# Routing steps that add their rows on TensorE, a query normalise on ScalarE, and counts a tile sooner

## The chip, the cores and the metric

One core of a Trainium2 chip runs the whole program. The metric is device time in microseconds (us) of one execution. The engines are named as in the profile: PE (TensorE), DVE (VectorE), ACT (ScalarE), POOL (GpSimd), and SP, which only starts DMAs here.

## The reference

The input `x` holds 16 tiles of 128 rows and 256 columns, `ctx` has the same shape. Four residual steps follow each other:

```python
x = x + tanh(g_xattn[0]) * attention(layernorm(x), ctx)      # 16 tiles, softmax over the rows
x = x + tanh(g_ffn[0])   * sparse_ffn(layernorm(x))          # top-k threshold on 1024 hidden units
x = x + tanh(g_xattn[1]) * conv_mix(ctx, ctx, layernorm(x))  # per head: long convolution of k*v, times q
x = x + tanh(g_ffn[1])   * moe(layernorm(x))                 # 64 experts, top 6, and a shared expert
```

In `sparse_ffn`, weights are ternary (-1, 0, 1 by a cut at half the mean magnitude), and of the 1024 hidden units of a row only the 102 largest are kept, so a threshold per row has to be found. In `conv_mix`, the result is linear in the query `q`: `out[j] = sum over i of conv(k_i * v_j) * q_i`.

## The kernel before, in words

Each engine has an instruction stream written by hand; semaphores order them. Most loops run over 16 tiles `b`, a few tiles unrolled at both ends and a hardware loop of pairs of tiles between. The routing and convolution run over `NPAIR` = 8 pairs.

**First blocks** (0 to about 134 us). Per tile DVE normalises the query, PE makes the scores, ACT the exponentials (L1101), PE the mix, DVE adds the rows (`add1`), `norm_h` (L1406 to L1411) normalises into `hs`, PE turns it (L783), ACT evacuates it as `hTs` (`evac_h`, L1109), PE expands it to 1024 columns (L792), and DVE keeps that in `z` (`keep_z`, L1419; its buffer shows as `Z`). A stage is two tiles behind its producer or four: block `b` takes tile `b` for the scores, `b - 2` for `norm_h` and `evac_h`, `b - 4` for `keep_z`. To find the threshold ACT counts the elements above a point, with a Sign pass over 128x1024 and an accumulated sum: `first_count(t)`, then a small step for a better point, then `second_count(t)` (all L1129 and L1138). DVE also makes the ternary weights: `out_weight_sums` (L1368, sum of magnitudes), PE a ones matmul over them, `weight_scale`, and `ternary` in two passes (L1373, L1374). For the output weights that happens at b = 16 and 17.

**Threshold** (about 134 to 200 us). DVE brackets the threshold from the counts (it starts at L1508), masks and takes maxima tile by tile; ACT counts beside it and then verifies; between verifications it copies convolutions (`keep_conv`) of the even heads out of PSUM.

**Second blocks** (200 to 294 us). DVE makes the sparse hidden rows `hh` (L1592), PE turns them (L859), ACT evacuates them, PE projects (L868), DVE adds and normalises (L1597 to L1603, statistics L1325 to L1328, each waiting for the one before), POOL makes 1/sqrt with a power (L618, twice a tile), DVE makes the query of the third step (`query3`, L1610), PE turns it and ACT stores it (`evac_q`).

**Routing** (294 to 478 us). Eight steps of two tiles. DVE multiplies the query and the convolved products (L1644 to L1650) and adds halves (`four`, L1654) into `quarters`; PE turns and adds four of these into PSUM `x3p` (`x3_turn`, L900); DVE adds it to `X` times the gate (`x3_add`, L1661) and takes statistics; POOL takes a power (`pow_pair`, L685); ACT normalises (L1218); PE turns the rows (`r_turns`, L910) and multiplies by the gate weights (`logits`); DVE picks six of 64 experts; PE counts the rows ahead of each (`ranks`, L929 to L932); DVE turns ranks into slots (from L1711 to L1719), and POOL scatters the 256 rows to their slots with 12 indirect DMAs (L688). Beside this runs the shared expert: `shared_up` (L943, three parts c = 0, 1, 2), SiLU on ACT, DVE's `shared_hidden` (L1724), `shared_down` (L954), and PE makes the odd heads' convolution for the next step. SP loads odd heads' products, even heads' convolved products (`load_even`, L448 to L450) and rows of `X` (`load_xh`).

PE's order in one routing step is this, and the even loads stand behind the odd ones in SP's:

```python
x3_turn(u)
...
    shared_up(w, 2)
...
    conv_odd(v_)
...
    shared_down(w)
r_turns(u)
logits(u)
shared_up(u, 0)
shared_up(u, 1)
ranks(u)
```

**Experts and tail** (478 us to the end). PE multiplies the scattered rows by the experts' weights; rows are gathered and added back.

## Time and profile before

| | |
|---|---|
| time, three runs | 804.15 us median (801.52 to 804.51) |
| the profiled execution | 802.15 us |
| its span in the trace | 800.4 us |
| busy, share of the span | PE 82%, DVE 62%, POOL 54%, ACT 35% |

The busy shares are means over stages of different kinds, so a stage must be read by itself. In the rows below times are microseconds from the start of the span; a row of the timeline gives the start, the length, engine, line, operation, output and inputs, how many instructions are taken together, and in brackets the idle time before it and what ended it.

### The profile page before, as it was taken

The page shows a single profiled execution, that of the slowest core. Times are in us where ns is not written, and L with a number is a line of the kernel's source. Part 1 is how long each engine was busy: PE and PEld are TensorE (multiplying, and loading weights), DVE is VectorE, ACT ScalarE, POOL GpSimd, SP SyncE. Part 2 cuts the span into 40 slices and gives each one's busy share as a digit, 9 for nine tenths or more (in the row PEclk, how much of TensorE's full clock was granted, in tenths as well). Part 3 has the DMA queues.
Part 4 walks back from the last instruction along what each step waited for, and adds up shares of the span by engine and source line. Part 5 has one row for each costly group of instructions (what it writes and reads, how often), then busy time and mean ns, then how long its engine had stood idle before and what let it go on. Part 6 is the DMA issues. An engine that isn't in the chain of part 4 may idle for free.

```text
span 800.4 us, 11867 instructions
## 1 busy us (share of the span) xinstructions
PE 652.5 (82%) x3036; PEld 492.8 (62%) x3036; DVE 494.1 (62%) x1622; ACT 278.4 (35%) x617; POOL 434.5 (54%) x449
## 2 busy tenths in 40 slices
PE   3698984763998866999897669999999999999930
PEld 2354541442887745777676458888878888888720
DVE  3887775898587777788885515444344433444432
ACT  2126667774232311343345222333323332333200
POOL 2577886130222210577777615666666777666752
PEclk9699999798899987999999779999999999999975
DMA  6447655478587925454446268999999999999687
GB/s 229 122 136 239 204 169 175 167 266 294 202 298 271 363 95 208 164 184 176 176 169 216 104 217 207 231 254 249 253 230 236 254 246 246 229 251 223 93 176 229
DMA packets 94692, 169.08 MB, mean 211 GB/s; under 512 B 10944, under 2 KB 60032, under 8 KB 94656
## 3 DMA queue, kind: packets, MB, share of 16 engines
q1 hardware_dynamic: 70368, 137.05, 50.7%
q0 software_dynamic: 23424, 30.70, 20.8%
q10 hardware_dynamic: 864, 0.93, 0.3%
q8 instruction: 13, 0.21, 0.1%
q14 instruction: 23, 0.19, 0.1%
HBM read 94.30 MB, written 74.33 MB: 211 GB/s over the span
## 4 chain that ended last, share of the span: by engine, by line
PE 58%; DVE 19%; issue 9%; DMA 6%; ACT 3%; POOL 3%; DVEq 1%; POOLq 0%; SPq 0%; ACTq 0%
PE psum L1014 13%; PE psum L1027 7%; PE psum L1018 7%; PE psum L792 6%; PE psum L1032 4%; PE psum L943 4%; PE psum L1002 4%; PE psum L868 3%; DVE hh L1527 2%; PE psum L954 2%; DMA acc<-hh,toki 2%; POOL xs_rows L688 2%; PE psum L764 2%; PE psum L774 2%; DVE hh L1592 1%
## 5 line engine op out<-in xcount | busy, mean ns | idle before, releaser
L725 POOL DMA_INDIRECT acc<-hh,toki x128 | 198.4, 1550 | 100.2 <-DVE hh L1839 55.9
L1839 DVE TENSOR_SCALAR hh<-psum,wtok 128x256 f32<-128x256 f32 x128 | 56.0, 479 | 154.2 <-DMA acc<-hh,toki 108.7
L1014 PE MATMUL psum<-qT,Z 128*128 128x256 f32 x512 | 122.4, 382 | 2.9 <-DVE hh L1829 2.9
L688 POOL DMA_INDIRECT xs_rows<-Z,slot x96 | 96.1, 1001 | 44.2 <-issue 26.1
L1014 PEld LDWEIGHTS psum<-qT,Z 128*128 128x128 f32 x512 | 93.1, 192 | 14.0 <-issue 3.8
L618 POOL TENSOR_TENSOR rstd<-mv,neghalf 128x1 f32<-128x1 f32 (+1 forms) x48 | 30.4, 634 | 101.5 <-DVE mv L1328 101.5
L1262 ACT ACTIVATE qT<-psum 128x512 f32<-128x512 f32 x64 | 38.2, 598 | 101.9 <-PE psum L1002 100.0
L792 PE MATMUL psum<-wt,hTs 128*128 128x512 f32 x128 | 62.1, 630 | 8.2 <-ACT hTs L1109 8.2
L1018 PE MATMUL psum<-qT,Z 128*112 128x256 f32 x256 | 65.7, 379 | 0.0
L1027 PE MATMUL psum<-Z,hh 128*128 128x256 f32 x256 | 60.6, 379 | 1.2 <-DVE hh L1829 1.2
L868 PE MATMUL psum<-wt,hh 128*128 128x256 f32 x256 | 59.2, 385 | 0.0
L1027 PEld LDWEIGHTS psum<-Z,hh 128*128 128x128 f32 x256 | 48.6, 190 | 8.5 <-DVE hh L1829 1.6
L868 PEld LDWEIGHTS psum<-wt,hh 128*128 128x128 f32 x256 | 48.4, 194 | 6.2
L1268 ACT ACTIVATE H<-psum 128x256 f32<-128x256 f32 x64 | 24.6, 384 | 77.7 <-PE psum L1014 75.4
L1018 PEld LDWEIGHTS psum<-qT,Z 128*112 128x112 f32 x256 | 45.3, 177 | 9.1
L943 PE MATMUL psum<-qT,wt 128*128 128x256 f32 (+1 forms) x192 | 49.1, 409 | 1.1 <-DVE H L1724 1.1
L792 PEld LDWEIGHTS psum<-wt,hTs 128*128 128x128 f32 x128 | 24.1, 198 | 36.6 <-issue 31.8
L1002 PE MATMUL psum<-ident,Z 128*128 128x128 f32 x256 | 40.9, 284 | 6.9 <-DMA Z<-xs_rows 6.9
L1002 PEld LDWEIGHTS psum<-ident,Z 128*128 128x128 f32 x256 | 30.2, 144 | 21.2 <-issue 16.9
L943 PEld LDWEIGHTS psum<-qT,wt 128*128 128x128 f32 (+1 forms) x192 | 36.3, 196 | 9.4 <-DVE H L1724 2.8
L1129 ACT ACTIVATE hh<-Z,thr 128x1024 bf16<-128x1024 f32 x32 | 36.6, 1143 | 0.5
L1032 PE MATMUL psum<-wt,hh 48*128 48x256 f32 x256 | 36.3, 402 | 0.0
(312 smaller groups left out, 1223.8 us busy)
## 6 DMA issues: line engine op xcount, KB each, us to landing
Z<-in_wexp SPq DMA_DIRECT2D x66, 496.0 KB, 4.3
xs_rows<-fill SPq DMA_DIRECT2D x64, 272.0 KB, 3.1
Z<-xs_rows SPq DMA_DIRECT2D x64, 272.0 KB, 5.0
kv_rows<-Z SPq DMA_DIRECT2D x12, 688.0 KB, 3.8
kvb<-kv_rows SPq DMA_DIRECT2D x8, 688.0 KB, 5.4
Z<-co_rows SPq DMA_DIRECT2D x8, 688.0 KB, 6.0
Z<-kv_rows SPq DMA_DIRECT2D x8, 688.0 KB, 4.7
acc<-fill SPq DMA_DIRECT2D x4, 1024.0 KB, 8.6
```

Source lines behind the costliest of these rows:

```text
L688: pool.indirect_dma_start(out=xs_rows[:, :], out_offset=bass.IndirectOffsetOnAxis(ap=slot[:, t, k:k + 1], axis=0), in_=H[:, t, :], in_offs ...
L725: pool.indirect_dma_start(out=acc[s % 2][:, :], out_offset=bass.IndirectOffsetOnAxis(ap=toki[:, g, j:j + 1], axis=0), in_=y_sb[:, s, j, :] ...
L792: m = pe.matmul(psum[:, 4 + 2 * par + c, :], hTs[:, par, k, :], wsyn[:, k, c * 512:(c + 1) * 512], start=(k == 0), stop=(k == 1))
L868: m = pe.matmul(psum[:, par, 0:D], hidT[:, par, c * P:(c + 1) * P], wout[:, c, :], start=(c == 0), stop=(c == 7))
L943: m = pe.matmul(s_up[c][0:fw, g * CAP:(g + 1) * CAP], wsgu_sb[:, k, g * FSH + f0:g * FSH + f0 + fw], xTs[:, w, k, :], start=(k == 0), stop ...
L1002: m = pe.transpose(pT[par][:, k * CAP + j * P:k * CAP + (j + 1) * P], xs_sb[:, s, j, k * P:(k + 1) * P], ident[:, :])
L1014: m = pe.matmul(pA[par][:, g * CAP:(g + 1) * CAP], wgu_sb[:, s, k, g * P:(g + 1) * P], xT[:, par, k, :], start=(k == 0), stop=(k == 1))
L1018: m = pe.matmul(pC[par][0:GU - 2 * P, 0:CAP], wgu_sb[:, s, k, 2 * P:GU], xT[:, par, k, :], start=(k == 0), stop=(k == 1))
L1027: pe.matmul(pY[q][:, j * D:(j + 1) * D], hid0[:, q, j * P:(j + 1) * P], wd0_sb[:, s + q, :], start=(j == 0), stop=False, skip_group_check= ...
L1032: m = pe.matmul(pY[q][:, j * D:(j + 1) * D], hid1[r, q, j * P:(j + 1) * P], wd1_sb[r, s + q, :], start=False, stop=True, skip_group_check= ...
L1262: act.activation(xT[:, par], pT[par][:, :].rearrange("p (k c) -> p k c", k=2), ACT.Copy).then_inc(xT_ready, 1)
L1839: m = dve.tensor_scalar(y_sb[:, s, j, :], pY[par][:, j * D:(j + 1) * D], wtok[:, g, j:j + 1], None, ALU.mult)
```

## The change

It does seven things:

- SP starts each even load before the odd load of the same step.
- The query normalise of the third step moves from DVE to ACT, which computes `x * rstd + shift`; POOL makes the shift with a multiplication and a subtraction after its power.
- The gate is multiplied into the queries when ACT stores them (the result is linear in the query).
- In a routing step PE first adds the rows `X` to the accumulator, by two matmuls with the identity, before it waits for `quarters`, and the turned quarters accumulate on top. ACT copies the sum back to `X` (`keep_rows`); DVE's `x3_add` is gone.
- In the first routing step PE does `ranks` before `shared_up`.
- ACT's counts run a tile sooner, and in blocks 16 and 17 ahead of `evac_h`.
- DVE's work on the output weights moves: the sums to block 14, the first sign pass to block 16, the second to the end of block 17 behind `norm_h`. ACT's `keep_conv(7)` moves behind all verifications, DVE's `counts()` behind the last maximum.

```diff
             for i in range(1, NPAIR):
+                sp.wait_ge(prod_done, 2 * i - 1)
+                load_even(i)
                 sp.wait_ge(conv_done, NPAIR + i)
                 load_odd(i)
-                sp.wait_ge(prod_done, 2 * i - 1)
-                load_even(i)
...
                     pow_tile(b - 1, var4_ready, rstd4_ready)
+                    pool.wait_ge(rstd4_ready, 3 * b - 2)
+                    alone(pool, "pool")
+                    pool.tensor_tensor(shift[:, bass.ds(b - 1, 1)], mv[:, b - 1, 0:1], rstd[:, bass.ds(b - 1, 1)], ALU.mult).then_inc(rstd4_ready, 1)
+                    pool.wait_ge(rstd4_ready, 3 * b - 1)
+                    alone(pool, "pool")
+                    pool.tensor_tensor(shift[:, bass.ds(b - 1, 1)], eps2[:, 0:1], shift[:, bass.ds(b - 1, 1)], ALU.subtract).then_inc(rstd4_ready, 1)
...
             def x3_turn(n):
-                pe.wait_ge(o3_ready, 2 * n + 2)
...
+                pe.wait_ge(x_in[n // 2], 32)
+                for q in range(2):
+                    pe.matmul(x3p[:, q * D:(q + 1) * D], ident[:, :], X[:, 2 * n + q, :],
+                              start=(q == 0), stop=False, skip_group_check=True)
+                pe.wait_ge(o3_ready, 2 * n + 2)
...
-                                          start=(s_ == 0), stop=(s_ == 3), is_transpose=True)
+                                          start=False, stop=(s_ == 3), is_transpose=True, skip_group_check=True)
...
                 logits(u)
+                if u == 0:
+                    ranks(u)
                 shared_up(u, 0)
                 shared_up(u, 1)
-                ranks(u)
+                if u:
+                    ranks(u)
...
+            for b in range(NT + 4):
+                if b in (NT, NT + 1):
+                    ahead(b)
+                    first_blocks(b, b % 2)
+                else:
+                    first_blocks(b, b % 2)
...
+                    ahead(b)
...
-                if t % 2 and t // 2 < NPAIR - 1:
+                if t % 2 and t // 2 < NPAIR - 2:
                     keep_conv(1 + t // 2)
+            keep_conv(NPAIR - 1)
...
+            def query3(b, par):
+                act.wait_ge(rstd4_ready, 3 * b + 3)
...
+                act.activation(hs[:, par, :], X[:, b, :], ACT.Identity, bias=shift[:, bass.ds(b, 1)],
+                               scale=rstd[:, bass.ds(b, 1)]).then_inc(hs_ready, 1)
...
-                act.activation(qx[:, :, b, :, 3:3 + HD], q, ACT.Copy)
+                act.activation(qx[:, :, b, :, 3:3 + HD], q, ACT.Identity, scale=tg[:, 2:3])
...
                 if there(b + 1):
                     evac_hidden(b + 1, 1 - par)
+                if there(b - 2):
+                    query3(b - 2, par)
                 if there(b - 3):
                     evac_q(b - 3, 1 - par)
...
+            def keep_rows(u):
+                act.wait_ge(o3T_done, u + 1)
+                act.activation(X[:, 2 * u:2 * u + 2, :], x3p[:, :].rearrange("p (t d) -> p t d", t=2), ACT.Copy).then_inc(x3_done, 1)
+
             def normalise(u):
+                act.wait_ge(x3_done, u + 1)
                 act.wait_ge(shift_ready, u + 1)
...
             for u in range(NPAIR):
+                keep_rows(u)
                 if u >= 1:
                     shared_silu(u - 1, 2)
...
-                if early == NT:
-                    out_weight_sums()
+                if early == NT - 2:
+                    out_weight_sums()
+                if early == NT:
+                    weight_scale(1, psum[:, 1, 0:1])
+                    below_cut(1)
                 if early == NT + 1:
-                    weight_scale(1, psum[:, 1, 0:1])
-                    ternary(1)
-                if there(b - 2):
-                    norm_h(b - 2, par)
+                    above_cut(1)
...
-            def x3_add(n):
-                dve.wait_ge(x_in[n // 2], 32)
-                dve.wait_ge(o3T_done, n + 1)
-                for q in range(2):
-                    t = 2 * n + q
-                    dve.scalar_tensor_tensor(X[:, t, :], x3p[:, q * D:(q + 1) * D], tg[:, 2:3], X[:, t, :], ALU.mult, ALU.add).then_inc(x3_done, 1)
```

The counts are one block sooner in this function of ACT; `below_cut` and `above_cut` are the two passes of `ternary`, and in block 17 `norm_h` stands at the head of DVE's block, in the others it stays where it was relative to the adds:

```python
def ahead(b):
    if b == 4:
        act.wait_ge(wabs_ready, 1)
        act.wait_ge(thr_ready, 1)
    if b >= 4:
        first_count(b - 4)
    if b >= 5:
        second_count(b - 5)
```

## Rows read from the trace of the kernel before

**Rows 1.** Windows: engines' busy us and instructions, PE's granted clock, DMA share, GB/s.

```profile
core 0: us, PE busy (x) PEld busy (x) DVE busy (x) ACT busy (x) POOL busy (x), PEclk, DMA share, GB/s
220.00:276.00 56.00, 50.11 (x270) 42.00 (x270) 45.35 (x114) 17.22 (x40) 12.28 (x21) 1.00 0.86 313
350.00:367.00 17.00, 15.23 (x83) 11.95 (x82) 15.08 (x57) 7.30 (x16) 12.84 (x14) 1.00 0.53 189
```

**Rows 2.** Timeline, end of the first blocks, DVE and ACT.

```profile
119.07 2.27 DVE L1368 TENSOR_REDUCE wabs<-kvb 128x1 f32<-128x2048 f32 x1
...
123.33 1.49 DVE L1373 TENSOR_SCALAR wt<-kvb,wneg 128x2048 f32<-128x2048 f32 x1
...
127.42 0.81 DVE L1411 TENSOR_SCALAR hs<-X,mv,rstd 128x256 f32<-128x256 f32 x1
...
128.76 0.38 ACT L1109 ACTIVATE hTs<-psum 128x256 f32<-128x256 f32 x1 [3.50 <-PE psum L783]
...
132.94 1.28 DVE L1419 SCALAR_TENSOR_TENSOR Z<-psum,wsc,bsyn_b 128x1024 f32<-128x1024 f32 x1 [3.51 <-PE psum L792]
...
137.10 1.13 ACT L1129 ACTIVATE hh<-Z,thr 128x1024 bf16<-128x1024 f32 x1
...
141.53 0.18 DVE L1508 TENSOR_SCALAR cnt<-cnt 128x16 f32<-128x16 f32 x1 [1.34 <-ACT hh L1129]
```

**Rows 3.** Timeline, second blocks: a power, a turn, two makings of `hh`.

```profile
216.73 1.42 POOL L618 TENSOR_TENSOR rstd<-mv,neghalf 128x1 f32<-128x1 f32 x1 [1.39 <-DVE mv L1328]
...
222.83 1.09 PE L859 MATMUL psum<-ident,hh 128*128 128x128 f32 x8 [0.26 <-DVE hh L1592]
...
253.79 1.28 DVE L1592 SCALAR_TENSOR_TENSOR hh<-Z,thr 128x1024 f32 x1
...
265.08 1.28 DVE L1592 SCALAR_TENSOR_TENSOR hh<-Z,thr 128x1024 f32 x1
```

**Rows 4.** Last query normalise (timeline); groups: busy us, mean ns, idle before.

```profile
292.95 0.41 DVE L1610 TENSOR_SCALAR hs<-X,mv,rstd 128x256 f32<-128x256 f32 x1 [0.44 <-POOL rstd L618]
...
L1218 ACT ACTIVATE Z<-X,shift,rstd 128x256 f32<-128x256 f32 x16 | 8.7, 592 | 54.9 <-DVE shift L1680 54.9
...
L626 POOL TENSOR_TENSOR Z<-ctxH_s 128x128 f32<-128x128 f32 x12 | 5.8, 484 | 0.0
...
L1262 ACT ACTIVATE qT<-psum 128x512 f32<-128x512 f32 x64 | 38.2, 598 | 101.9 <-PE psum L1002 100.0
```

**Rows 5.** Timeline, first routing step.

```profile
297.81 1.23 DVE L1654 TENSOR_TENSOR hh<-Z 128x1024 f32<-128x1024 f32 x1
...
300.71 0.38 SPq L450 DMA_DIRECT2D Z<-co_rows  x1
...
306.01 0.43 DVE L1644 TENSOR_TENSOR Z<-Z 128x256 f32<-128x256 f32 x1 [1.87 <-DMA Z<-co_rows]
...
310.03 0.87 DVE L1661 SCALAR_TENSOR_TENSOR X<-psum,tg,X 128x256 f32<-128x256 f32 x2
...
314.63 0.66 PE L910 MATMUL psum<-ident,Z 128*128 128x128 f32 x4 [2.94 <-ACT Z L1218]
...
317.74 5.93 PE L943 MATMUL psum<-qT,wt 128*128 128x256 f32 x16
...
323.85 0.19 DVE L1711 TENSOR_TENSOR msum<-mask 128x64 bf16<-128x64 bf16 x1 [2.32 <-PE psum L932]
```

**Rows 6.** Timeline, steady routing steps: PE and POOL.

```profile
349.14 2.86 PE L954 MATMUL psum<-wsd_sb,H 128*128 128x256 f32 x12 [0.91 <-DVE H L1724]
...
354.07 3.67 PE L943 MATMUL psum<-qT,wt 128*128 128x256 f32 x16
...
359.74 0.96 POOL L688 DMA_INDIRECT xs_rows<-Z,slot  x1 [0.56 <-DVE slot L1719]
...
363.61 1.36 POOL L688 DMA_INDIRECT xs_rows<-Z,slot  x1 [0.30 <-issue]
...
366.57 0.72 POOL L685 TENSOR_TENSOR rstd<-mv,neghalf 128x2 f32<-128x2 f32 x1 [0.35 <-DVE mv L1675]
...
417.31 2.86 PE L954 MATMUL psum<-wsd_sb,H 128*128 128x256 f32 x12 [0.91 <-DVE H L1724]
```

More of the change, by code:

```diff
@@ L798, in first_blocks @@
                     pe.wait_ge(w_ready, 1)
-                if type(b) is int and b == NT + 1:
+                if type(b) is int and b == NT:
                     pe.wait_ge(attn_ready, NT)
@@ L950, in shared_down @@
                 pe.wait_ge(shid_ready, 3 * w + 3)
-                pe.wait_ge(x3_done, min(2 * w + 4, NT))
+                pe.wait_ge(x3_done, min(w + 2, NPAIR))
                 for j in range(2):
@@ L1141, in second_count @@
                 ahead_count(2 * t + 2 if t < NT - 1 else 2 * NT - 1, t, thr_2, cnt_2)
-            for b in range(NT + 5):
-                first_blocks(b, b % 2)
-                if b == 0:
-                    act.wait_ge(wraw_in, 16)
-                    act.activation(hidden[:, :, :], wraw[0], ACT.Abs, accum_out=wabs[:, 0:1]).then_inc(wabs_ready, 1)
-                if b == 5:
+            def ahead(b):
+                if b == 4:
                     act.wait_ge(wabs_ready, 1)
                     act.wait_ge(thr_ready, 1)
+                if b >= 4:
+                    first_count(b - 4)
                 if b >= 5:
-                    first_count(b - 5)
-                if b >= 6:
-                    second_count(b - 6)
+                    second_count(b - 5)
[5 more added lines that the diff above has]
+                    first_blocks(b, b % 2)
+                    if b == 0:
+                        act.wait_ge(wraw_in, 16)
+                        act.activation(hidden[:, :, :], wraw[0], ACT.Abs, accum_out=wabs[:, 0:1]).then_inc(wabs_ready, 1)
+                    ahead(b)
             second_count(NT - 1)
@@ L1193, in evac_hidden @@
                                ACT.Copy).then_inc(hidT_ready, 1)
+            def query3(b, par):
+                act.wait_ge(rstd4_ready, 3 * b + 3)
+                if later(b):
+                    act.wait_ge(qT_full, b - 1)
+                act.activation(hs[:, par, :], X[:, b, :], ACT.Identity, bias=shift[:, bass.ds(b, 1)],
+                               scale=rstd[:, bass.ds(b, 1)]).then_inc(hs_ready, 1)
             def evac_q(b, par):
@@ L1197, in evac_q @@
                 q = psum[:, 6 + par, 0:D].rearrange("p (l h j) -> p l h j", l=2, j=HD)
-                act.activation(qx[:, :, b, :, 3:3 + HD], q, ACT.Copy)
-                act.activation(qx[:, :, b, :, 0:3], q[:, :, :, HD - 3:HD], ACT.Copy)
-                act.activation(qx[:, :, b, :, 3 + HD:WIDE], q[:, :, :, 0:3], ACT.Copy).then_inc(qT_ready, 1)
+                act.activation(qx[:, :, b, :, 3:3 + HD], q, ACT.Identity, scale=tg[:, 2:3])
+                act.activation(qx[:, :, b, :, 0:3], q[:, :, :, HD - 3:HD], ACT.Identity, scale=tg[:, 2:3])
+                act.activation(qx[:, :, b, :, 3 + HD:WIDE], q[:, :, :, 0:3], ACT.Identity, scale=tg[:, 2:3]).then_inc(qT_ready, 1)
             def second_block(b, par):
@@ L1370, in ternary, with below_cut, above_cut @@
             def ternary(w):
-                raw, signs = wraw[w], wt[:, 2 * w:2 * w + 2, :]
-                link(dve.tensor_scalar(signs, raw, wneg[:, w:w + 1], None, ALU.is_lt))
-                dve.scalar_tensor_tensor(signs, raw, wcut[:, w:w + 1], signs, ALU.is_gt, ALU.subtract).then_inc(w_ready, 1)
+                below_cut(w)
+                above_cut(w)
+            def below_cut(w):
+                link(dve.tensor_scalar(wt[:, 2 * w:2 * w + 2, :], wraw[w], wneg[:, w:w + 1], None, ALU.is_lt))
+            def above_cut(w):
+                signs = wt[:, 2 * w:2 * w + 2, :]
+                dve.scalar_tensor_tensor(signs, wraw[w], wcut[:, w:w + 1], signs, ALU.is_gt, ALU.subtract).then_inc(w_ready, 1)
             def query(b, par):
@@ L1428, in first_blocks @@
                     input_moments(early - 2)
+                if early == NT + 1:
+                    norm_h(b - 2, par)
                 if there(b):
@@ L1446, in first_blocks @@
                     first_point()
+                if there(b - 2) and early != NT + 1:
+                    norm_h(b - 2, par)
+                if early == NT - 2:
+                    out_weight_sums()
                 if early == NT:
-                    out_weight_sums()
+                    weight_scale(1, psum[:, 1, 0:1])
+                    below_cut(1)
                 if early == NT + 1:
-                    weight_scale(1, psum[:, 1, 0:1])
-                    ternary(1)
-                if there(b - 2):
-                    norm_h(b - 2, par)
+                    above_cut(1)
             def dve_pipeline(first, last, per, body):
@@ L1548, in _ @@
                     mask_tile(t + 1)
-                if t == NT - 2:
-                    counts()
                 dve.wait_ge(masked, t + 1)
@@ L1553, in _ @@
                 dve.max(m9[:, t, 1:9], hh[:, t % 4, :]).then_inc(max_done, 1)
+            counts()
             dve.wait_ge(max_done, NT)
@@ L1604, in add2 @@
                 moments(X[:, b, :], b, var4_ready)
-            def query3(b, par):
-                dve.wait_ge(rstd4_ready, b + 1)
-                if later(b):
-                    dve.wait_ge(qT_full, b - 1)
-                dve.tensor_scalar(hs[:, par, :], X[:, b, :], mv[:, b, 0:1], rstd[:, bass.ds(b, 1)], ALU.subtract, ALU.mult).then_inc(hs_ready, 1)
             def second_block(b, par):
@@ L1618, in second_block @@
                     add2(b - 1)
-                if there(b - 2):
-                    query3(b - 2, par)
             dve_pipeline(-2, NT + 1, 14, second_block)
@@ L1744, in _ @@
                 if u >= 0:
-                    x3_add(u)
                     x3_stats(u)
```

4 lines of the change are left out of this document (2 added, 2 removed).

## The prediction

> **What bounds the kernel now.** I read the page by 40 slices first, to split the span into stages, then the windows of two stages, then the timeline at each place that the diff touches. The experts after 478 us are set by PE and the diff has nothing in them, so I looked only at what stands ahead of them. The windows [rows 1] give the next clue. In the second blocks PE is busy for 50.11 of 56 us and in a routing step for 15.23 of 17, both at full clock: each stage has a tenth or so of PE's time to give and no more. In neither is DVE, ACT or POOL busier than PE, so what fills the rest must be chains that close from step to step.
>
> At the end of the first blocks [rows 2] the chain is DVE's. A reduction of 2.27 us and two sign passes of the output weights, up to 127.42, stand ahead of the last normalised rows. These go by PE's turn to ACT (128.76, idle 3.50 for it), PE's expansion and DVE's last keep at 132.94. ACT then counts from 137.10 in three passes, and DVE, waiting 1.34 for them, starts its bracket at 141.53.
>
> In the second blocks [rows 3] two makings of `hh` two tiles apart start at 253.79 and 265.08: 5.65 us a tile. PE waits for that making (0.26 at 222.83), so DVE's order sets the pace: of its 114 instructions in the window, eleven a tile, many are links that wait for the one before.
>
> The first routing step [rows 5] has PE idle 2.94 us before it turns the rows at 314.63. A steady step [rows 6] takes (417.31 - 349.14) / 4 = 17.04 us from one shared down product to the next, each after a wait of 0.91 for DVE. POOL is nearly as full: 12.84 busy in twelve scatters and a power, with 0.30 of issue ahead of a scatter that waits for nothing.
>
> **The change part by part.** The sum is made against the profiled execution, 802.15 us, which is 2.00 under the median of the runs, 804.15.
>
> *End of the first blocks.* Three edits act here: sums at block 14, one sign pass later, counts a tile sooner. Ahead of the last normalise the 2.27 us reduction goes, and the second sign pass, 127.42 - 123.33 - 1.49 = 2.60. It could start at 127.42 - 4.87 = 122.55 [rows 2]. ACT's new order takes some of it back. In the last two blocks a first and a second count stand ahead of the evacuation of the turned rows. The three last passes of before take 141.53 - 137.10 = 4.43, hence 3 x 1.13 and about 0.52 for each of two small steps; a pair is 1.13 + 0.52 + 1.13 = 2.78. The pair of block 17 waits for the keep of tile 13, which DVE does right after the normalise: 122.55 + 0.81 + 1.28 = 124.6, plus 2.78 is 127.4. From the start of the evacuation to the last keep is 132.94 - 128.76 = 4.18, so that keep starts at 131.6 and ends at 132.9. The last first count, at 137.10 before, starts there: 4.2 sooner, and the same three passes follow it. I take 4.1. At most 4.87 can come out, if the counts hold nothing up. At least 0.7, if the moved reduction is paid whole at block 14 and one pass more of 1.13 falls on ACT's chain: 4.1 - 2.27 - 1.13. Moving one of ACT's convolution copies behind the checks, and DVE's counts behind the last maximum, I cost at nothing: ACT has idle time there, and without it a copy of this kind would be about a pass, 1.13.
>
> *Second blocks.* DVE loses one instruction of 0.41 a tile [rows 4]. What is late next is PE, idle for 5.89 of 56 us [rows 1], or 0.59 a tile. In the looped eight tiles I take 0.43 (the instruction and its gap): 3.4. In the three unrolled ones ahead PE has but 0.26 to give: 0.8. Together 4.2; bounds 2 (half comes back as other gaps) and 11 x 0.5 = 5.5. The instruction now runs on ACT at 592 ns, the price of ACT's same form [rows 4]; ACT is busy for 17.22 of 56 us, which hides it, and without that cover it would cost its 0.59 a tile. POOL gets a multiplication and a subtraction of 128x1 a tile. No row has one. The nearest is a 128x128 at 484 ns [rows 4]; the bounds are 0.1 and 0.63 each, I take 0.35. POOL is busy for 12.28 of 56, so in the loop this hides too. Queued behind the two new waits is only the next tile's power, for which DVE waits.
>
> The POOL power took 1.42 at 216.73 [rows 3] and one of twice the columns 0.72 at 366.57 [rows 6], so something holds POOL at times. The Trainium skill, SBUF — State Buffer, section "Who interferes with whom", says that a VectorE instruction with two SBUF inputs and a GpSimd instruction reading SBUF lock a shared port pair, and whoever comes first holds it for the whole instruction. By that every one of four POOL instructions a tile could wait out a `hh` making; the trace shows one that took 1.42. The sum stays at 4.2, since ACT and POOL idle most of the time there; the other outcome is the second rival, which has its own row.
>
> At the end of the second blocks nothing hides the new chain: DVE waited 0.44 for POOL's power at 292.95 and then took 0.41 [rows 4]. Now two POOL instructions (0.7) and 0.59 on ACT stand there for the 0.41, and DVE is there sooner by its two last normalises, 0.82, of which I count 0.66, as neighbours overlap. That is 0.2, and with a hand-over more 0.4 later; by the bounds of POOL's price 0.1 sooner to 1.0 later.
>
> *First routing step.* SP put the second even load out at 300.71, behind an odd one that waits for a convolution; now it goes when the first product is done, about 298.2, where the sum of products at 297.81 begins [rows 5]. DVE's wait of 1.87 at 306.01 then goes. The two adds that start at 310.03 (0.87) go too, and ACT copies 128x512 from PSUM instead, 0.60 [rows 4], on the same chain. The first turn of rows, at 314.63, comes 1.87 + 0.87 - 0.60 = 2.1 sooner, at 312.5. The accumulation matmuls run while PE waits there and cost nothing; without that cover they would be 0.46 (below).
>
> Then ranks before the shared up products. Before, these ran for 5.93 at 317.74, soon after PE's idle time, to 323.67; the same 16 take 3.67 at 354.07, where the granted clock was 1.00 [rows 1, 6]. And DVE, whose mask had been made meanwhile, waited 2.32 at 323.85 for the ranks [rows 5]. After, PE is through with the logits at 312.5 + (317.74 - 314.63) = 315.6, waits for the mask about as long as DVE had waited, 2.3, and starts the shared products at 317.9. It ends them at 321.6 if they take 3.67, 2.1 sooner, or at 323.8 if they take 5.93 again, and PE has idled here too, 0.1 later. DVE loses its wait of 2.32, and where DVE sets the second step, that counts in addition. So after the 0.4 from above: 2.1 + 2.32 - 0.4 = 4.0 at most, -0.1 - 0.4 = -0.5 at least. I take the middle, 1.7. The scatters of the first step start sooner, but the last one is set by the steps behind.
>
> *Steady steps.* PE adds two 128x256 matmuls a step, 2 x 3.67 / 16 = 0.46 [rows 6], in the time in which it waits for the quarters or in its stream. DVE loses 0.87 [rows 5], so the 0.91 that PE waited for it goes. PE alone: 15.23 + 0.46 and the other waits, 17.00 - 15.23 - 0.91 = 0.86, make 16.55. POOL's loop is as tight: it waited 0.35 for the power's input and 0.56 for a slot [rows 6], so 17.04 - 0.35 - (0 to 0.56) = 16.1 to 16.7. I take 16.55, 0.49 less, in five steps that repeat: 2.5; bounds 1.5 (0.3 a step) and 3. ACT's copy a step, 0.60, hides in ACT's 9.7 idle [rows 1]. The last step and what follows, twelve scatters and the experts, I leave as they are.
>
> The sum is 4.1 + 4.2 + 1.7 + 2.5 = 12.5: 802.15 - 12.5 = 789.65 from the profiled execution, 791.65 from the median. I take 790.5.
>
> **The rivals.** First: ACT's counts and the moved reduction eat the gain at the end of the first blocks. For it: in the last blocks ACT is in the chain from PE to PE [rows 2]. Against: it idled 3.50 there. It leaves 0.7 of 4.1: 790.5 + 3.4 = 793.9.
>
> Second: POOL or PE sets the second blocks, and nothing is gained there. If each of four POOL instructions a tile takes 1.42 as at 216.73 [rows 3], they sum to 5.7, and the tile stays at 5.65. For it: DVE makes `hh` now just when POOL begins. Against: the shorter power. 790.5 + 4.2 = 794.7.
>
> Third, on the other side: POOL's scatters stretch. One took 1.36 where most took 0.96 [rows 6], and DVE and ACT now work at other moments of the step. POOL has no slack to speak of, so each 0.40 counts. Of 96 scatters it takes 12.5 / 0.40 = 31 to eat the gain, which is where it decides, and 45 to be slower: 790.5 + 18 = 808.5. With 60 it is 814.5. For it: the row. Against: it is the long one of its step.
>
> Fourth, better: PE stays at full clock in the first step (4.0), 0.6 a step (3.0), and the two stages before give 4.87 and 5.5. That is 17.4, so 785.6.
>
> Fifth: two parts don't do what they say. The even load arrives as late as before, and the steps stay at 17.04 because POOL set them: 790.5 + 1.7 + 2.5 = 794.7. For it: POOL's issue gaps of 0.30 are untouched. Against: POOL waited 0.91 a step for DVE.
>
> **How the numbers follow.** Forecast 0.50, first rival 0.11, second 0.11, fifth 0.08, fourth 0.08, third 0.06, and two or three of the first, second and fifth together 0.06, which is 798 to 802. About 0.5% can be told from no change here: 800.1 to 808.2. Of the forecast and the single rivals only the third passes 800; the pile of rivals comes to about there, and I add 0.02 for it. Faster 0.86, same 0.08, slower 0.06. The forecast's own range is 787 to 794. The range for 8 in 10, 784 to 798, leaves out the third and the pile, 0.12, and a few hundredths at each end.
>
> **What would show it.** Right: the last first count at about 133, the `hh` makings 5.2 apart, the first turn of rows 2 sooner after the start of the stage, the shared down products 16.5 apart with no wait on DVE before them, POOL's waits for slots gone. Wrong: the evacuation that was at 128.76 standing behind counts for longer than 3 us; POOL instructions of 1.4 one after the other; ranks of the first step behind more than 3 us of PE's idle time and shared products still near 5.9; scatters mostly above 1.2.

## The result and the profile after

The changed kernel takes 793.35 us (median of nine runs, 792.3 to 795.65) against 803.22 (ten runs): ratio 0.9881, interval 0.9863 to 0.9898. The forecast was 790.5 with 784 to 798, so the time lies inside, and the gain is 9.9 where 12.5 were worked out. The profiled execution has a span of 790.3 against 800.4, 10.1 less. This is where those went, by the start of the same piece of work in both traces:

| start of | before | after | gained up to here | in this stage | forecast |
|---|---|---|---|---|---|
| eleventh keep (DVE) | 105.80 | 105.27 | 0.53 | 0.5 | 0 |
| last first count (ACT) | 137.10 | 132.34 | 4.76 | 4.2 | 4.1 |
| second bracket (DVE) | 141.53 | 138.61 | 2.92 | -1.8 | 0 |
| first making of hidden rows | 198.90 | 195.81 | 3.09 | 0.2 | 0 |
| fourth making of hidden rows | 210.12 | 206.12 | 4.00 | 0.9 | 0 |
| last making of hidden rows | 276.39 | 268.99 | 7.40 | 3.4 | 4.2 |
| first product of queries | 294.93 | 288.14 | 6.79 | -0.6 | -0.4 |
| scatters of step 1 (counted from 0) | 342.69 | 333.76 | 8.93 | 2.1 | 2.1 |
| scatters of step 6 | 427.90 | 416.85 | 11.05 | 2.1 | 2.5 |
| first down product of the second pair of experts | 488.82 | 479.88 | 8.94 | -2.1 | 0 |
| end | 800.4 | 790.3 | 10.1 | 1.2 | 0 |

The eleventh keep (`keep_z` of the eleventh tile; first line before, second after) is the last one ahead of DVE's moved work, so the end of the first blocks is measured from there. The half microsecond ahead of it need not be the change's: in a second profile of the kernel before (last experiment) this keep starts at 104.81.

```profile
105.80 1.27 DVE L1419 SCALAR_TENSOR_TENSOR Z<-psum,wsc,bsyn_b 128x1024 f32<-128x1024 f32 x1
105.27 1.27 DVE L1461 SCALAR_TENSOR_TENSOR Z<-psum,wsc,bsyn_b 128x1024 f32<-128x1024 f32 x1
```

At the end of the first blocks these are rows of DVE, ACT and POOL (start, length, engine, line, and in brackets the idle time and what ended it):

```profile
123.64 2.83 DVE L1416 SCALAR_TENSOR_TENSOR wt<-kvb,wcut,wt 128x2048 f32<-128x2048 f32 x1
131.02 1.28 DVE L1461 SCALAR_TENSOR_TENSOR Z<-psum,wsc,bsyn_b 128x1024 f32<-128x1024 f32 x1 [3.11 <-PE psum L798]
136.53 0.18 DVE L1551 TENSOR_SCALAR cnt<-cnt 128x16 f32<-128x16 f32 x1 [4.22 <-DMA kv_rows<-qT]
138.61 0.17 DVE L1554 TENSOR_SCALAR cnt<-cnt 128x16 f32<-128x16 f32 x1
...
132.34 1.15 ACT L1142 ACTIVATE hh<-Z,thr 128x1024 bf16<-128x1024 f32 x1 [1.60 <-DVE Z L1461]
...
123.64 4.15 POOL L625 TENSOR_TENSOR qT<-ctxH_s 128x288 f32<-128x288 f32 x3
...
130.14 2.09 POOL L625 TENSOR_TENSOR qT<-ctxH_s 128x288 f32<-128x288 f32 x3
```

The last keep (131.02) and the last first count (132.34) are 1.9 and 4.8 sooner than their rows of before [rows 2], or 1.4 and 4.2 from the eleventh keep. But DVE then idles 4.22, and no longer for ACT: it waits until POOL's products of the last head are stored. The row at 141.53 before was the second of two brackets; the first had run under ACT's counts, at 138.46. Now the first starts at 136.53, and the second, two us of DVE's own work later, at 138.61. So 1.8 of what the counts had gained is lost.

The second blocks, with the PE work at their start:

```profile
197.15 3.67 PE L865 MATMUL psum<-ident,hh 128*128 128x128 f32 x16 [4.12 <-DVE hh L1637]
200.62 3.96 PE L874 MATMUL psum<-wt,hh 128*128 128x256 f32 x16
...
242.42 1.28 DVE L1637 SCALAR_TENSOR_TENSOR hh<-Z,thr 128x1024 f32 x1 [0.51 <-issue]
247.62 1.28 DVE L1637 SCALAR_TENSOR_TENSOR hh<-Z,thr 128x1024 f32 x1
258.30 1.28 DVE L1637 SCALAR_TENSOR_TENSOR hh<-Z,thr 128x1024 f32 x1
...
247.97 1.35 POOL L618 TENSOR_TENSOR rstd<-mv,neghalf 128x1 f32 x1 [1.68 <-DVE mv L1364]
253.64 0.80 POOL L677 TENSOR_TENSOR shift<-mv,rstd  x1 [0.27 <-POOL rstd L618]
```

From 247.62 to 258.30 two tiles take 10.68, or 5.34 a tile, against 5.65 [rows 3]. DVE has the same order less one instruction, PE still waits for its `hh`, and every second tile the loop's own turn stands open as 0.51 of issue; before, two waits of issue in the same pair of tiles were about as long together (0.20 at 242.09 and 0.27 at 248.06). The chain that hands the stage over to the routing is longer:

```profile
285.48 0.19 POOL L680 TENSOR_TENSOR shift<-eps,shift 128x1 f32<-128x1 f32 x1 [0.18 <-POOL shift L677]
...
285.70 0.60 ACT L1220 ACTIVATE hs<-X,shift,rstd 128x256 f32<-128x256 f32 x1 [0.49 <-POOL shift L680]
...
288.14 0.43 DVE L1681 TENSOR_TENSOR Z<-Z 128x256 f32<-128x256 f32 x1 [3.65 <-ACT Z L1228]
```

DVE waits 3.65 there for the last stored queries, where before it waited 0.44 for the power [rows 4] and, behind the last normalise, 1.30 ahead of this product.

The first routing step, of SP's queue, DVE, ACT, PE and POOL:

```profile
291.01 0.32 SPq L450 DMA_DIRECT2D Z<-co_rows  x1
...
296.59 0.42 DVE L1681 TENSOR_TENSOR Z<-Z 128x256 f32<-128x256 f32 x1
...
299.83 0.60 ACT L1247 ACTIVATE X<-psum 128x512 f32<-128x512 f32 x1 [11.78 <-PE psum L910]
...
304.58 0.66 PE L920 MATMUL psum<-ident,Z 128*128 128x128 f32 x4 [1.01 <-ACT Z L1253]
309.70 0.24 PE L939 MATMUL psum<-mask,tri 128*128 128x64 bf16 x1 [2.66 <-DVE mask L1726]
309.96 5.67 PE L953 MATMUL psum<-qT,wt 128*128 128x256 f32 x16
...
333.76 0.96 POOL L694 DMA_INDIRECT xs_rows<-Z,slot  x1 [1.60 <-DVE slot L1749]
```

The even load goes out 2.87 after the products begin (5.78 before, 300.71 against 294.93 [rows 5]), and the wait of 1.87 at the third product is gone. PE idles 2.66 for the mask, and the shared products behind it take 5.67, nearly as long as the 5.93 of before.

A steady step in the same view, and its windows (PE, weight loads, DVE, ACT and POOL busy, then PE's granted clock, DMA share, GB/s):

```profile
350.37 0.96 POOL L694 DMA_INDIRECT xs_rows<-Z,slot  x1 [0.54 <-DVE slot L1749]
...
356.25 2.76 PE L964 MATMUL psum<-wsd_sb,H 128*128 128x256 f32 x12
361.33 3.67 PE L953 MATMUL psum<-qT,wt 128*128 128x256 f32 x16
364.98 1.11 PE L903 MATMUL psum<-X,ident 128*128 128x256 f32 x4
...
366.99 0.95 POOL L694 DMA_INDIRECT xs_rows<-Z,slot  x1 [0.55 <-DVE slot L1749]
```

```profile
212.00:268.00 56.00, 51.63 (x284) 44.09 (x282) 44.78 (x110) 24.83 (x52) 25.34 (x44) 1.00 0.87 315
350.00:367.00 17.00, 16.28 (x91) 13.14 (x90) 14.57 (x58) 7.89 (x17) 12.81 (x14) 1.00 0.55 189
```

The shared down product no longer waits for DVE (0.91 before [rows 6]), and the step is 366.99 - 350.37 = 16.62. PE is busy for 16.28 of 17, against 15.23 [rows 1], and POOL still waits 0.54 for its slots: PE is the bound now.

### The profile page after: what moved, and what is told of

Read it like the earlier page. It is cut to its first block, busy times and chain, and to the rows that moved or that the text cites. A ratio compares the mean times of both kernels' runs of the same rounds, so it can differ in the third digit from the quotient of the medians.

```text
span 790.3 us, 12013 instructions
## 1 busy us (share of the span) xinstructions
PE 649.8 (82%) x3068; PEld 495.2 (63%) x3068; DVE 483.0 (61%) x1590; ACT 293.4 (37%) x641; POOL 446.0 (56%) x481
## 4 chain that ended last, share of the span: by engine, by line
PE 64%; DVE 13%; issue 7%; DMA 7%; POOL 4%; ACT 2%; DVEq 1%; SPq 1%; POOLq 0%; ACTq 0%
PE psum L1027 13%; PE psum L1040 7%; PE psum L1031 7%; PE psum L798 5%; PE psum L953 5%; PE psum L874 5%; PE psum L1045 4%; PE psum L1015 4%; DVE hh L1573 2%; PE psum L964 2%; POOL xs_rows L694 2%; DMA acc<-hh,toki 2%; PE psum L910 2%; PE psum L770 2%; PE psum L865 2%
## 5 line engine op out<-in xcount | busy, mean ns | idle before, releaser
L618 POOL TENSOR_TENSOR rstd<-mv,neghalf 128x1 f32<-128x1 f32 (+1 forms) x48 | 36.6, 763 | 75.8 <-DVE mv L1364 75.8
```

## The experiments

Each kernel is the changed one with the edit shown, except the last. Besides their times, four stage lengths of their profiles are compared, since these repeat to about 0.1 where nothing in them was touched (the first step to 0.8, and 63.58 in the last line is an exception), while whole runs of one kernel spread over 2 to 10 us. The bracket is measured from the eleventh keep, the last hidden rows from the fourth making (the third in the expectations); "first step" is from the first product of queries to the scatters of step 1.

| kernel | ratio to before, interval | eleventh keep to second bracket | fourth to last hidden rows | first step | steady step |
|---|---|---|---|---|---|
| before (its second profile) | | 35.73 (35.73) | 66.27 (66.22) | 47.76 (46.94) | 17.04 (17.03) |
| changed | 0.9881, 0.9863-0.9898 | 33.34 | 62.87 | 45.62 | 16.62 |
| ranks behind | 0.9853, 0.9808-0.9899 | 33.34 | 62.82 | 41.72 | 16.61 |
| store's wait behind | 0.9878, 0.9832-0.9924 | 31.54 | 62.83 | 45.96 | 16.61 |
| query on DVE | 0.9919, 0.9886-0.9953 | 33.39 | 67.01 | 45.45 | 16.61 |
| rows on DVE | 0.9919, 0.9891-0.9947 | 33.39 | 62.88 | 47.33 | 17.04 |
| counts late | 0.9909, 0.9881-0.9936 | 33.29 | 62.85 | 45.76 | 16.63 |
| even load late | 0.9939, 0.9915-0.9964 | 33.43 | 62.87 | 50.09 | 16.62 |
| DVE's order back | 0.9926, 0.9899-0.9954 | 34.50 | 63.58 | 45.51 | 16.62 |

**Ranks behind.**

```diff
-                if u == 0:
-                    ranks(u)
                 shared_up(u, 0)
                 shared_up(u, 1)
-                if u:
-                    ranks(u)
+                ranks(u)
```

> The changed kernel, but in the first routing step ranks stand behind both shared_up parts again, as before the change. Theory: ranks first makes PE sit idle for the mask (2.66 us at 309.70 in the changed kernel), and shared_up behind it still takes 5.67; with ranks behind, shared_up starts 2.9 sooner, the first slots come some 3 later, and the second step's slots 1 to 2.5 sooner: 1 to 2.5 us faster than the changed kernel as a whole. Rival: the early scatters of the first step are what lets POOL start the second step in time; then the second step's first scatter comes 1 to 3 later and the whole is slower by as much.

PE and POOL in the first step of this kernel:

```profile
306.79 3.67 PE L953 MATMUL psum<-qT,wt 128*128 128x256 f32 x16
310.30 0.19 PE L939 MATMUL psum<-mask,tri 128*128 128x64 bf16 x1
...
312.92 1.25 POOL L694 DMA_INDIRECT xs_rows<-Z,slot  x1 [9.85 <-DVE slot L1746]
329.53 0.96 POOL L694 DMA_INDIRECT xs_rows<-Z,slot  x1 [0.53 <-DVE slot L1746]
```

From the first product of queries the first slots come 0.8 later, not 3, and step 1's scatters 3.9 sooner. PE had no wait for the mask, and the shared products ran in 3.67. The three further kernels with ranks behind (below) have first slots 2.7 to 3.3 later and first steps of 43.6 to 44.2; the changed kernel and the five others with ranks first and nothing else of this step touched have 45.5 to 46.0. So ranks first costs 1.2 to 4.2. How much goes with PE's clock: the shared products took 3.67 at a granted clock of 1.00 here, and in those three 4.70 (at 0.77) and twice 5.36 (at 0.67), where the changed kernel has 5.67 (at 0.64). In the whole time, 790.84, the interval and that of the changed kernel overlap. PE in the kernel with four extra matmuls:

```profile
306.40 5.36 PE L955 MATMUL psum<-qT,wt 128*128 128x256 f32 x16
```

**The store's wait behind the first bracket.**

```diff
-            for a in range(2):
-                dve.wait_ge(kvq_out[a], 16 * ((NH - EARLY_HEADS) // 2))
...
             bracket(thr, True)
+            for a in range(2):
+                dve.wait_ge(kvq_out[a], 16 * ((NH - EARLY_HEADS) // 2))
```

> The changed kernel, but DVE waits for the store of the last head's products behind its first bracket, not ahead of it. Theory: in the changed kernel DVE waited 4.22 us for that store (to 136.53) although the first counts it brackets were there at 133.5, so the first bracket (2.1 us), which before ran under ACT's last counts, fell behind them. Moved, the mask loop starts 1.9 sooner, and the whole is 1.5 to 2 us faster than the changed kernel. Rival: the last count of ACT, done at 136.7, sets the start anyway, and nothing changes (within 0.3 at the mask loop).

```profile
134.37 0.17 DVE L1549 TENSOR_SCALAR cnt<-cnt 128x16 f32<-128x16 f32 x1 [1.41 <-ACT hh L1142]
137.47 0.36 DVE L1554 TENSOR_SCALAR cnt<-cnt 128x16 f32<-128x16 f32 x1 [1.43 <-ACT hh L1142]
...
199.71 4.52 PE L874 MATMUL psum<-wt,hh 128*128 128x256 f32 x16
```

Both brackets now wait for ACT. The eleventh keep starts at 105.93 in this profile, and from there the second bracket comes 1.8 sooner: the store was the wait, and of the size expected. Of that, 1.6 is still there at the first hidden rows (194.90), 1.0 at the fourth making (205.77) and 0.7 at the scatters of step 1 (333.70). PE started its turns 1.6 sooner, but its first projection took 4.52 where it took 3.96, and 3.62 at full clock. The whole is not 1.5 to 2 faster, as expected, but the same (793.05 against 793.35).

**Query on DVE; rows on DVE.** Two parts undone: the query goes from ACT back to DVE, without POOL's two instructions, and the rows from PE and ACT back to DVE, with the gate.

```diff
-                if there(b - 2):
-                    query3(b - 2, par)
...
+                if there(b - 2):
+                    query3(b - 2, par)
```

> The changed kernel, but the query normalise of the third step on DVE again, without POOL's two instructions a tile; the gate stays in the queries. Theory: the 4.3 us that the second blocks gained come from this move alone; they go back to 11.3 a pair of tiles from 10.7, and the end of the stage gives 0.6 to 0.9 back: 3 to 4 us slower than the changed kernel. Rival: the second blocks gained because PE met other DMA traffic or another order, and the move costs at its end what it saves: within 1 us of the changed kernel.

```diff
-                keep_rows(u)
...
-                    pe.matmul(x3p[:, q * D:(q + 1) * D], ident[:, :], X[:, 2 * n + q, :],
-                              start=(q == 0), stop=False, skip_group_check=True)
...
+                    x3_add(u)
```

> The changed kernel, but the rows are added on DVE with the gate again (no accumulating matmuls with the identity, no copy of the sum on ACT, plain copies of the queries). Theory: the step of 16.62 us goes back to 17.04 in five steps (2.1), with 0.9 at the first and 0.3 to 0.5 given back where the queries are copied faster: 2 to 3 us slower than the changed kernel. Rival: POOL's scatters set the step and the two matmuls cost PE 0.46 of it: no more than 0.5 slower.

The query put back lengthens the second blocks from 62.87 to 67.01, 0.7 more than before had; the hand-over gives 0.35 back. The rows put back bring the step to 17.04 again and the first step to 47.33. POOL in that kernel:

```profile
352.10 0.96 POOL L694 DMA_INDIRECT xs_rows<-Z,slot  x1 [0.56 <-DVE slot L1746]
...
369.14 0.96 POOL L694 DMA_INDIRECT xs_rows<-Z,slot  x1 [0.55 <-DVE slot L1746]
```

The first step is 1.7 longer where 0.9 was expected. Both rivals fall, and each part does what the forecast said of it, with other sizes.

**Counts late; DVE's order back.** The end of the first blocks in two halves.

```diff
...
+            for b in range(NT + 5):
+                first_blocks(b, b % 2)
...
                 if b >= 5:
-                    second_count(b - 5)
-
-            for b in range(NT + 4):
-                if b in (NT, NT + 1):
-                    ahead(b)
-                    first_blocks(b, b % 2)
...
+                    first_count(b - 5)
+                if b >= 6:
+                    second_count(b - 6)
```

> The changed kernel, but ACT's counts run a tile later again and nowhere ahead of the evacuation of the turned rows; DVE keeps its new order. Theory: most of the 5.0 us at the end of the first blocks come from DVE's order; without the sooner counts ACT has eight passes of about 1.4 left when the last rows are evacuated near 126, so DVE's second bracket comes 1 to 2 later than 138.61, and the whole is 1 to 2 slower. Rival: the sooner counts are the larger part, then it is 3 or more later.

```diff
...
-                if early == NT + 1:
-                    norm_h(b - 2, par)
...
-                if there(b - 2) and early != NT + 1:
+                if early == NT:
+                    out_weight_sums()
+                if early == NT + 1:
+                    weight_scale(1, psum[:, 1, 0:1])
+                    ternary(1)
+                if there(b - 2):
                     norm_h(b - 2, par)
-                if early == NT - 2:
-                    out_weight_sums()
-                if early == NT:
-                    weight_scale(1, psum[:, 1, 0:1])
-                    below_cut(1)
-                if early == NT + 1:
-                    above_cut(1)
```

> The changed kernel, but DVE's work on the output weights stands in blocks 16 and 17 again, all of it ahead of the last normalised rows; ACT's counts stay a tile sooner and ahead of the evacuations. Theory: DVE's order brings what the end of the first blocks gained; without it the last keep starts 4 to 5 later than 131.02, the second bracket 3 to 5 later than 138.61, and the whole is 3 to 5 slower. Rival: the store of the last products, which landed at 136.5 in any case, hides most of it: 1 to 2 later at the second bracket.

DVE with its order back, the last keep and both brackets:

```profile
134.08 1.28 DVE L1461 SCALAR_TENSOR_TENSOR Z<-psum,wsc,bsyn_b 128x1024 f32<-128x1024 f32 x1 [5.11 <-PE psum L798]
137.17 0.18 DVE L1547 TENSOR_SCALAR cnt<-cnt 128x16 f32<-128x16 f32 x1 [1.80 <-DMA kv_rows<-qT]
139.85 0.23 DVE L1550 TENSOR_SCALAR cnt<-cnt 128x16 f32<-128x16 f32 x1 [0.69 <-ACT hh L1142]
```

Both expectations missed at the bracket. All from the eleventh keep: with late counts the last keep (129.45) is 1.2 sooner still and ACT's last pass 1.6 later, but the store's wait ends at the same time (136.24), and the second bracket comes at the same time. So at the bracket the sooner counts are worth nothing as the kernel stands. With DVE's order back the last keep is 3.0 later but the bracket only 1.2: the rival, the store, is right. Each half alone gets within 1.2 of the whole. The kernel with DVE's order back took 796.52, 3 longer than the changed one; what goes beyond the 1.2 lies in later stages, which the edit does not touch.

**Even load late.**

```diff
-                sp.wait_ge(prod_done, 2 * i - 1)
-                load_even(i)
                 sp.wait_ge(conv_done, NPAIR + i)
                 load_odd(i)
+                sp.wait_ge(prod_done, 2 * i - 1)
+                load_even(i)
```

> The changed kernel, but each even load stands behind the odd load again. Theory: only the first routing step sees it: DVE waits some 1.9 to 2.9 for the second even load, the first slots come 2 to 2.5 later than 312.47, the steps stay at 16.62, and 1 to 2 remain at the end. Rival: the load is hidden by the sum of products in every step and nothing moves (within 0.5 at the first slots).

```profile
301.08 0.43 DVE L1681 TENSOR_TENSOR Z<-Z 128x256 f32<-128x256 f32 x1 [3.08 <-DMA Z<-co_rows]
```

The wait is 3.08, and the first step 50.09, 4.5 longer: twice what was expected. The rest of it is PE: it idles 4.16 ahead of the turned rows in place of 1.01, and the logits then take 1.97 and not 1.10, the shared products 5.54.

**Extra matmuls.** Products with the identity that nobody reads, in PE's waiting time. First 13 ahead of the second blocks, five of them ahead of the verdict's product (a ones matmul over the result of the verification); then these with three other edits (ranks behind, the store's wait behind, eight extra ones ahead of the third expert); then only four, behind the verdict's product, with ranks behind; and beside it ranks behind and the store's wait without any.

```diff
             pe.matmul(psum[:, 0, 0:1], onesf[:, :], bad[:, :], start=True, stop=True).then_inc(ones_done, 1)
+            for _ in range(4):
+                pe.matmul(psum[:, 2, 0:D], ident[:, :], wout[:, 0, :], start=True, stop=True)
```

> The changed kernel with 13 extra matmuls of 128x256 on PE whose results nobody reads, five ahead of the product that sums the verdict and eight behind it, in the time in which PE waits for the first hidden rows. Theory: the second blocks start at the lower clock because PE sat idle; kept busy, the first 16 turns take near 2 us and not 3.67, the third making of hidden rows comes 1.5 to 2 sooner against the first, and that stays to the end. Rival: the turns are bound by something else (the DMA traffic of that stretch), and the distance stays at 10.3.

> The changed kernel with ranks behind shared_up in the first step, the store's wait behind the first bracket, the 13 extra matmuls ahead of the second blocks, and eight more ahead of the third expert's product. Theory: 4.2 from the first routing step, 1.0 from the bracket that the clock no longer takes back, 1.5 to 2 at the start of the second blocks, 1.5 at the start of the experts: some 8 faster than the changed kernel, 783 to 786. Rival: the later stages give back what a sooner start brings, and it stays near 790.

> The changed kernel with ranks behind shared_up in the first step and the store's wait behind the first bracket, no extra matmuls. Theory: the bracket's 1.0 is eaten again at the start of the second blocks, where PE comes to its higher clock no sooner, so this is within 0.5 of the kernel with ranks behind alone (span 787.6). Rival: the 1.0 stays where the later stages fall differently: 786.6.

> The changed kernel with ranks behind shared_up in the first step and only four extra matmuls of 128x256, behind the verdict's product, which fit in the 4.1 us in which PE waits there. Theory: PE's first 16 turns fall from 3.67 to between 2.2 and 3 without moving the first hidden rows; the third making of hidden rows comes 0.7 to 1.5 sooner against the first (10.3 in the changed kernel), and the whole is as much faster than with ranks behind alone. Rival: four are too few for the clock to rise before the turns, and nothing moves.

PE with four extra ones:

```profile
193.08 3.76 PE L859 MATMUL psum<-wt,ident 128*128 128x256 f32 x8
197.35 2.29 PE L867 MATMUL psum<-ident,hh 128*128 128x128 f32 x16 [0.51 <-DVE hh L1636]
```

The 16 turns take 2.29 where they took 3.67: PE's clock, not the DMAs, had made them slow, as the windows of both stretches show (last section). From the first to the fourth making it takes 8.8 in all three kernels with extra matmuls, and 9.7 to 11.2 in all the others. Thirteen were too many. They held up the verdict's product (the first hidden rows came at 199.24, from the eleventh keep 2.2 later than in the changed kernel), as one matmul leaves two instructions and costs 0.8 to 0.9 at the lower clock, twice what I had sized; with the other edits 791.03 came out, 0.9869 of before (0.9844 to 0.9893), not 783 to 786, and the eight ahead of the third expert brought nothing (from step 6 to the second expert pair 63.79, with 62.7 to 63.7 in the others). The 13 alone gave 0.9924 (0.9898 to 0.9949), no faster than the changed kernel. Four leave the first hidden rows in place, and the last ones come 1.0 sooner than with ranks behind alone. That kernel is the best of all: 788.62, ratio 0.9821 (0.9794 to 0.9848), below the changed kernel's interval. Ranks behind with the store's wait gave 0.9835 (0.9807 to 0.9862), and its median is that of ranks behind alone (790.94 and 790.84), as expected; its profile, 789.6, is 2 longer, with the first step's shared products slow again (4.70). The last differences between the three are within their intervals, so what four extra matmuls bring to the whole is not shown.

**The kernel before, again.**

> The kernel before, unchanged, profiled a second time. In the first profile it took 60.92 us from the seventh step's first scatter (427.90) to the first down product of the second pair of experts (488.82); the changed kernel and its variants took 62.7 to 63.8. Theory: that stretch of the first profile was short by chance, PE coming to its higher clock at a good moment, and a second profile shows 62.5 to 64, with the span longer than 800.4 by as much if the stages ahead agree. Rival: the change itself lengthens the stretch by 2, and the second profile shows 60.9 again.

It took 804.15 against 801.28 of the same kernel beside it (ratio 1.0026, 0.9992 to 1.0059), and the stretch from step 6 to the second expert pair 488.19 - 425.30 = 62.89. The changed kernels have 62.7 to 63.8. So the 60.92 of the first profile was chance, as far as two profiles tell, and the 2.1 that the table of the result counts as lost there need not be an effect of the change. In both traces the third expert's product waits for the same chain; PE idled 2.89 and took 1.97 for eight instructions in the first profile, 3.44 and 2.55 in the second.

The part of the expectation on the span was not met in its size: 802.3, 1.9 more, with this product 0.6 sooner and what follows 2.5 longer. What follows takes 310.4 to 314.1 in all kernels, with the same code, so the last 1.2 of that table is no effect either. Against this profile the first step gains 1.3 and not 2.1, and the way from the first to the fourth making (9.71 here, 11.22 in the first profile, 10.31 after) gains nothing. The stages that the edits reach make 8.6 to 9.4 of the 9.9: 2.4 at the bracket, 3.4 in the second blocks, -0.6 at the hand-over, 1.3 to 2.1 in the first step, 2.1 in the steady steps.

## Why the prediction came out as it did

**End of the first blocks: 4.1, measured 2.4** from the eleventh keep (2.9 with what was there before it). The working up to ACT's last counts held: the last keep is 1.4 sooner (worked out: 1.3), the last first count 4.2 (4.2). The step that failed is "The last first count, at 137.10 before, starts there: 4.2 sooner, and the same three passes follow it". They do, but the bracket behind them has a second wait, for the store of the last products, which came 31.3 after the eleventh keep with ACT's counts sooner or later. It showed in no row of before, as ACT came later. The code has it in front of the bracket; I named only ACT as late next. The first rival holds in a small part: the sooner counts cost 1.2 at the last keep, but nothing at the bracket.

**Why that store is late.** POOL's last products stand behind its slow ones at 123.64, three in 4.15, where the last three took 2.09 at 130.14; DVE's second sign pass runs beside the slow ones. The Trainium skill, SBUF — State Buffer, section "Who interferes with whom", has a VectorE instruction with two SBUF inputs contend with a GpSimd instruction that reads SBUF. That pass reads two, and the rows agree. It is nothing new: before, the same three took 5.18, with both passes beside them, and the store went out at 133.78 (now 132.69).

```profile
123.69 5.18 POOL L625 TENSOR_TENSOR qT<-ctxH_s 128x288 f32<-128x288 f32 x3
```

No run here moved the pass away from the products, so this cause is argued, not shown.

**Second blocks: 4.2, measured 3.4.** The place and the cause are right, shown by the query put back; the term was mis-sized. In the loop 0.43 a tile stood for the instruction and its gap, 3.4 for eight tiles; the period fell by 0.31, and the eight gained 2.45. In a row of before the making, at 253.79 [rows 3], starts 0.33 behind the query normalise, as neighbours overlap; the prediction counts that at the hand-over (0.66 for two) but not here:

```profile
253.46 0.41 DVE L1610 TENSOR_SCALAR hs<-X,mv,rstd 128x256 f32 x1 [0.19 <-issue]
```

Ahead of the loop 0.95 came where 0.8 stood. The second rival fell. In the loop one of POOL's instructions a tile is held beside DVE's making, which reads `z` twice: a power for 1.35 or a multiplication for 0.80. That is what that section of the Trainium skill's page SBUF — State Buffer has for two inputs. But the new instructions take 0.19 each when nothing holds them, POOL is busy for 25.34 of 56 (12.28 before [rows 1]), and only ACT's query waits for them, in ACT's idle time.

**Hand-over: -0.4, measured -0.6.** POOL's two instructions with their waits are 0.7, and ACT's three copies of the last queries, with the gate as scale, take 0.50, 0.34 and 0.36 where plain ones took 0.41, 0.26 and 0.28.

**First step: 2.1, measured 2.1**, and that is luck: it is 1.3 against the second profile of before, and three terms were wrong on their own. The even load was worth 4.5 with its consequences where 1.87 stood in the sum, and the rows 1.7 where 0.87 - 0.60 stood. Ranks first cost 1.2 to 4.2 where the sum took the middle of a range. The wait for the mask was seen (2.3, and 2.66 came), and so was the case that came, "if they take 5.93 again, and PE has idled here too". The step that failed is "DVE loses its wait of 2.32, and where DVE sets the second step, that counts in addition": it did not count, as with ranks behind step 1's scatters come sooner, not later. Whether the products are slow does not hang on ranks first alone: with ranks behind they took 3.67 in one kernel of four.

**Steady steps: 2.5, measured 2.1.** "2 x 3.67 / 16 = 0.46" is wrong: the 16 of that row are instructions, two for each matmul, so the two matmuls cost 0.95 (four instructions in 1.11, overlapping). The step still came out at 16.62 for 16.55, which is luck in part: other waits on PE fell from 0.86 to 0.69, and the quarters' turns up to the next product from 1.95 to 1.74. POOL does not set it, as the fifth rival had it: the rows put back on DVE give exactly 17.04 with the same scatters. That PE does is read from its busy time; no run took work off PE alone.

**Third rival:** scatters over 1.2 numbered seven of 96, against six before. It is not what happened.

**Costed at nothing:** the move of ACT's convolution copy and of DVE's counts was not undone by itself. Between the second bracket and the first making 0.2 was gained.

## What to carry to other kernels

When a chain is shortened, list every wait in front of its next instruction in the code, with the time at which each is met; the trace names only the last. Measure a stage from the nearest point ahead of it that the change does not touch: from the start of the span the bracket's gain was 2.9 in these two profiles, from the eleventh keep 2.3 to 2.4 with either profile of before and every kernel that leaves this stage alone. An early result is worth no more than the stage that needs it, and it is dear when an engine must stand still for it: ranks first cost PE a wait of 2.66. A few matmuls in a wait that is known to be long can shorten the stage behind it, if they fit in it: four did here, 13 held up the chain. Sized from rows, an instruction of the trace is not a matmul of the program.

## What the runs showed of the hardware

Behind 4.12 us idle, PE's 16 turns took 3.67; behind four extra matmuls and 0.51 idle they took 2.29. Windows of the changed kernel, the fourth over its 16 turns, and one of the kernel with four extra matmuls over the same turns:

```profile
190.00:195.00 5.00, 0.56 (x2) 0.50 (x2) 3.11 (x13) 0.00 (x0) 0.00 (x0) 0.50 1.01 335
195.00:200.00 5.00, 2.85 (x14) 2.85 (x15) 3.50 (x4) 0.84 (x1) 0.00 (x0) 0.50 1.05 344
200.00:205.00 5.00, 5.00 (x26) 4.47 (x25) 0.82 (x2) 1.21 (x2) 0.00 (x0) 0.87 1.06 355
197.15:200.62 3.47, 3.47 (x16) 3.47 (x17) 2.43 (x2) 1.02 (x1) 0.00 (x0) 0.50 1.04 341
...
197.35:199.56 2.21, 2.11 (x16) 1.71 (x16) 2.21 (x2) 1.03 (x1) 0.00 (x0) 1.00 1.04 337
```

The granted clock is 0.50, that is 1.2 GHz, in the first two and over the turns, 0.87 on the mean of the third, and 1.00 (2.4 GHz) from 212 on; with the extra matmuls it is 1.00 over the turns, at the same DMA share of 1.04. So work that begins 1.6 sooner may end 1.0 sooner: with the store's wait behind, the turns ran at 0.50 as well, and the projection behind them at 0.79 where the changed kernel had 0.91. Stages of untouched code differ by 1 to 2 us between kernels and between two profiles of one kernel; the clock has a share in that, and no run shows how large. What decides when it rises within such a stretch stays open.
